# A state-space block and a window layer on eight cores: fp32 taps for two convolution tiles, a new start-up and tail

## The chip, the cores and the metric

The kernel runs on eight cores of one Trainium2 chip. Each core does one image of the batch by itself; no core waits for another. The time is device microseconds of the slowest core. TensorE is called PE in the rows, VectorE DVE, ScalarE ACT, GpSimd POOL; SP queues DMAs.

## The reference

The input is 8 images of 192 channels and 48 x 48 pixels, fp32. Layer 0 is the one that changes:

```python
xin, z = split(x_hwc @ in_proj_w.T)                       # 384 channels each
u = silu(depthwise_conv3x3(xin, conv_w) + conv_b)         # padding 'SAME'
dt_low, Bp, Cp = split(u @ x_proj_w.T)                    # 12, 16, 16
delta = softplus(dt_low @ dt_proj_w.T + dt_proj_b)
h_t = exp(delta_t * A) * h_{t-1} + delta_t * u_t * B_t    # over 2304 pixels, 16 states
y_t = sum_s(h_t[s] * C_t[s]) + u_t * D_param
out = (layernorm(y) * ln_g + ln_b) * silu(z)
fused = fuse_w @ (out_proj_w @ out) + fuse_b
x1 = x + instance_norm(fused)                             # over all pixels of a channel
```

Layer 1 makes windows of its input, multiplies them by a sedenion weight, projects, and ends in an MLP. It follows the instance norm of layer 0, and none of its code changes.

## The kernel before, in words

The 384 inner channels are three tiles of 128 (m = 0, 1, 2), the 2304 pixels six chunks of 8 rows (384 pixels). A function `emit(n)` of each engine writes its instructions of step n, with 16 sub-steps s in it; n runs from −2 to 7. In step n the scan of chunk n is done (kind "S" in the table `when`), together with the convolution, x_proj and dt of chunk n+1 ("A"), the input projection of chunk n+2 ("X") and the output of chunk n−1 ("O"). So n = −2 and −1 are the start-up, n = 0 to 5 the six scans, and n = 6 (`NS`) the tail of layer 0. The order on each engine is written out by hand through the `s ==` conditions; there is no scheduler. An instruction waits on semaphores whose counts the class `Count` works out from such events. PSUM is named by use: two banks `far`, one each `gather` and `cps`, and the `fill` banks, which the list `uses` hands out in turn; `use` lets TensorE wait until the one before in a bank has been read.

One state s of a chunk: ScalarE writes the decays exp(delta * A) of three tiles into PSUM (L686), POOL the drives delta * u * B (L867), VectorE scans tiles 0 and 1, scales state s−1 by C (L939), and scans tile 2 (L949); TensorE spreads C over the partitions (L467) and adds and transposes the products in nine matmuls (L472, `gather_up`); POOL scales the third tile (L842).

The convolution of a tile is done on TensorE with diagonal matrices: a tap is a 128x128 matrix with the tap's weights on its diagonal, and the pixels are read with an offset in a padded room. Operands are split in two parts in the fast type fp32r, so a tap is three matmuls of 398 columns (L398) and a tile is 27. ScalarE writes the high part of a tile (L591, `take_xin`), VectorE the low one (L892, `x_low`, from the bank and the high part). The 27 matmuls are cut in slices that stand between the gathers: tile 1 at s = 0, 1, tile 2 at s = 2 to 4, tile 0 later for the next chunk. ScalarE adds the bias (L608, `take_conv`) at s = 0, 2 and 5 for tiles 0, 1, 2; at s = 5 it goes on with silu of u and of the gate (L652, L657), with a table load on either side, and then the decays of s = 6. TensorE does x_proj (L411) at s = 6, VectorE takes the low part of its rows (L1026, `low_low`) at s = 8, and dt (L421) follows.

Start-up, in the order of TensorE: input projection of chunk 0 (L383, L384), its three tiles of convolution, x_proj, `merge_out` (fuse_w times out_proj_w, L363 and L364), x_in of tile 0 for chunk 1, dt. VectorE makes the diagonals (L908) for all three tiles, copies the merged weights (`take_out_weights`, L929), adds the delta's parts (L956), makes the first drive (L968, in `first_inputs`) and then the low parts of chunk 1. ScalarE stores the rows of B and C (L787 to L791), which DMAs broadcast.

Layernorm of a chunk: VectorE's statistics (L1035, L1038) at s = 6, four small POOL operations (L825 to L831, `row_scales`) at s = 7, ScalarE's normalise (L598) at s = 8, transposes back (L429), affine (L631), gate, out_proj with the merged weights (L439 to L448). In the tail nothing else hides that chain. There `warm_up` (L356) puts matmuls without use ahead of the transposes, and the three transposes share banks with each other's reads.

## Time and profile before

| | |
|---|---|
| median of 3 runs | 750.06 us (749.51 to 750.12) |
| the profiled execution | 746.56 us |
| its span, core 7 | 744.7 us |
| spans of cores 0 to 7 | 734.2, 744.6, 742.3, 744.3, 743.5, 734.2, 733.1, 744.7 |
| PE busy | 635.8 us (85%) |
| DVE busy | 520.6 us (70%) |
| POOL busy | 412.0 us (55%) |
| ACT busy | 389.6 us (52%) |

The span reaches from the first to the last instruction of the slowest core. Layer 0 fills it up to 474.6 us, layer 1 the rest, so a share of the whole span says little on a stage. A matmul of fp32 operands stands in the trace as two records, one of fp32r operands as one. The records of matmuls overlap, as they are pipelined: what one costs is the distance to the next, not its duration. A row that says "x2" merges two instructions.

### The profile page before, as it was taken

To read this page: it belongs to the slowest core of one execution; us is meant where nothing else is said; L and a number is where in the kernel's file an instruction comes from. 1 tells how busy PE (TensorE), PEld (TensorE's weight loads), DVE (VectorE), ACT (ScalarE), POOL (GpSimd) and SP (SyncE) were. 2 spreads that over 40 slices of the span, in tenths; PEclk is the share of its full clock that TensorE was granted. 3 is DMA by queue.
4 is the path that set the end of the run, shared out by engine and by line. 5 is a ranking of instruction groups with operands and counts; after the bars stand their busy time and mean duration, and the time that the engine had idled before them with its cause. 6 is when DMAs were issued, how large, how long until landed. Compare 5 with 4: busy or idle time off the path is not lost. (4 is left out here: it accounts for less than half of the span.)

```text
span 744.7 us, 10801 instructions; the slowest of 8 cores (733.1 to 744.7 us)
## 1 busy us (share of the span) xinstructions
PE 635.8 (85%) x3872; PEld 533.1 (72%) x3872; DVE 520.6 (70%) x826; ACT 389.6 (52%) x761; POOL 412.0 (55%) x287
## 2 busy tenths in 40 slices
PE   8978879779967978896675678779999999999998
PEld 5767458457845865593455565569999999999997
DVE  6189899999999999998799995386233333342434
ACT  2367665786687778666855754345133123132243
POOL 1069879889987999898699893385000000000000
PEclk9999899999999999999867678889999999999999
DMA  8144323322332333247523310300000000000000
GB/s 173 12 126 111 96 90 111 87 91 85 108 94 88 95 103 92 72 116 184 152 77 112 88 43 1 95 1 1 2 13 1 13 13 1 13 14 1 13 1 25
DMA packets 38693, 48.67 MB, mean 65 GB/s; under 512 B 7152, under 2 KB 37872, under 8 KB 38384
## 3 DMA queue, kind: packets, MB, share of 16 engines
q1 hardware_dynamic: 35520, 44.36, 21.8%
q10 hardware_dynamic: 3120, 3.62, 1.7%
q8 instruction: 31, 0.51, 0.3%
q14 instruction: 22, 0.18, 0.1%
HBM read 45.90 MB, written 2.06 MB: 64 GB/s over the span
## 5 line engine op out<-in xcount | busy, mean ns | idle before, releaser
L867 POOL TENSOR_TENSOR drive<-du,brow 128x1152 f32<-128x1152 f32 x95 | 252.1, 2655 | 38.8 <-DVE du L960 38.8
L949 DVE TENSOR_TENSOR_SCAN hst<-far,carry,drive 128x384 f32<-128x384 f32 x160 | 155.2, 1001 | 7.2 <-ACT far L686 7.1
L686 ACT ACTIVATE far<-delta,aneg 128x384 f32<-128x384 f32 x192 | 110.7, 585 | 70.8 <-DVE hst L949 63.1
L472 PE MATMUL gather<-ident,prod 128*128 128x128 f32 x864 | 125.1, 296 | 21.8 <-ACT gather L686 21.4
L472 PEld LDWEIGHTS gather<-ident,prod 128*128 128x128 f32 x864 | 111.2, 154 | 31.5 <-issue 28.3
L1347 PE MATMUL wps<-xm,weights 128*128 128x144 f32 x768 | 129.1, 291 | 1.0 <-POOL tpm L1275 0.8
L842 POOL TENSOR_TENSOR prod<-hst,crow 128x384 f32<-128x384 f32 x96 | 98.2, 1023 | 41.1 <-DVE hst L949 23.9
L1251 POOL TENSOR_SCALAR trs<-tmv 96x3 f32<-96x3 f32 x16 | 4.0, 253 | 205.7 <-DVE tmv L1561 205.1
L1347 PEld LDWEIGHTS wps<-xm,weights 128*128 128x128 f32 x768 | 108.0, 192 | 3.8 <-POOL tpm L1275 1.7
L467 PE MATMUL cps<-low,pick_r 128*128 128x384 f32 x96 | 48.1, 501 | 56.4 <-DVE prod L939 51.8
L939 DVE TENSOR_TENSOR prod<-hst,cps 128x768 f32<-128x768 f32 x96 | 89.1, 928 | 3.0 <-DVE hst L949 3.0
L398 PE MATMUL fill<-xin_high,weights_r 128*128 128x398 f32 x324 | 90.6, 356 | 0.0
L949 DVE TENSOR_TENSOR_SCAN hst<-gather,carry,drive 128x384 f32<-128x384 f32 x80 | 79.4, 993 | 6.9 <-PE gather L472 6.9
L467 PEld LDWEIGHTS cps<-low,pick_r 128*128 128x128 f32 x96 | 19.2, 200 | 87.7 <-DVE prod L939 77.5
L1457 ACT ACTIVATE neg<-wps 128x144 f32<-128x144 f32 x24 | 7.0, 292 | 140.2 <-PE wps L1347 140.2
L686 ACT ACTIVATE gather<-delta,aneg 128x384 f32<-128x384 f32 x96 | 56.1, 585 | 21.6 <-DVE hst L949 21.2
L1575 DVE TENSOR_TENSOR ypre<-wps,neg 128x144 f32<-128x144 f32 x24 | 7.4, 307 | 81.3 <-ACT neg L1457 81.3
L398 PEld LDWEIGHTS fill<-xin_high,weights_r 128*128 128x128 f32 x324 | 59.6, 192 | 0.4 <-issue 0.4
L398 PE MATMUL fill<-weights_r 128*128 128x398 f32 x162 | 56.6, 349 | 0.0
L1347 PE MATMUL wps<-tpp,weights 128*128 128x144 f32 x212 | 43.6, 288 | 0.0
L1347 PE MATMUL wps<-tpm,weights 128*128 128x144 f32 x172 | 35.4, 288 | 0.0
L1347 PEld LDWEIGHTS wps<-tpp,weights 128*128 128x128 f32 x212 | 33.4, 191 | 0.0
(212 smaller groups left out, 1143.3 us busy)
## 6 DMA issues: line engine op xcount, KB each, us to landing
brow<-rows_dram SPq DMA_DIRECT2D x96, 192.0 KB, 3.0
crow<-crows_dram SPq DMA_DIRECT2D x96, 192.0 KB, 3.2
out_dram<-x_a SPq DMA_DIRECT2D x8, 144.0 KB, 1.8
weights<-wmm_dram ACTq DMA_DIRECT2D x1, 1024.0 KB, 8.8
weights<-wkt_dram ACTq DMA_DIRECT2D x1, 1024.0 KB, 11.7
x_a<-x_dram SPq DMA_DIRECT2D x1, 936.0 KB, 8.1
out_dram<-x_b SPq DMA_DIRECT2D x8, 72.0 KB, 2.0
weights<-wmt_dram ACTq DMA_DIRECT2D x1, 512.0 KB, 13.4
```

What stands on the lines that cost most here:

```text
L398: last = nc.tensor.matmul(o[:, 0:RUN], diag[part == 1][:, m, tap, :], xin_flat[part == 2][:, m, dy * WIDE + dx:dy * WIDE + dx + RUN], star ...
L467: nc.tensor.matmul(cps[:, 0:TC], pick_r[:, ST + s:ST + s + 1].broadcast_to([P, P]), low[:, par, :], start=True, stop=True).then_inc(c_spre ...
L472: return nc.tensor.matmul(gather_flat[:, bass.ts(b, P)], src[:, b % ND, bass.ts(b // ND, P)], ident[:], is_transpose=True, start=(s == "ud ...
L686: nc.scalar.activation(decay[m], delta[:, par, m, :], ACT.Exp, scale=aneg[:, m, s:s + 1]).then_inc(decayed.sem, 1)
L842: nc.gpsimd.tensor_tensor(prod[:, slot(n, s), ND - 1], hst[:, s % RING, ND - 1], crow[:, state % RING, :], ALU.mult).then_inc(pooled.sem, 1)
L867: nc.gpsimd.tensor_tensor(drive[:, t % RING], du[:], brow[:, t % RING, :].unsqueeze(1).broadcast_to([P, ND, TC]), ALU.mult).then_inc(drive ...
L939: nc.vector.tensor_tensor(prod[:, slot(n, s), 0:2], hst[:, s % RING, 0:2], cps[:, 0:TC].unsqueeze(1).broadcast_to([P, 2, TC]), ALU.mult).t ...
L949: nc.vector.tensor_tensor_scan(hst[:, s % RING, m, :], decay[m], drive[:, s % RING, m, :], carry[:, s, m:m + 1] if n.off else 0.0, ALU.mul ...
L1251: nc.gpsimd.tensor_scalar(trs[:, r, 0], tmv[:, r, :, 1], EPS, 1.0, ALU.add, ALU.mult).then_inc(tve.sem, 1)
L1347: last = nc.tensor.matmul(wps[:, t, bass.ts(int(minus), WT)], w, x, start=(e == 0), stop=(e == len(todo) - 1))
L1457: nc.scalar.activation(neg[:, t, :], wps[:, t, WT:2 * WT], ACT.Copy).then_inc(neg_set.sem, 1)
L1575: nc.vector.tensor_tensor(ypre[:, t, :], wps[:, t, 0:WT], neg[:, t, :], ALU.subtract).then_inc(ypre_set.sem, 1)
```

## The change

- Tiles 1 and 2 of the convolution, for chunks 1 to 5 (done in steps n = 0 to 4), are nine fp32 matmuls a tile in place of 27 in fp32r. `take_xin` writes them in plain fp32, and VectorE's `x_low` of these tiles goes. The slices become 4, 4, 1 taps of tile 1 at s = 0, 1, 2 and 1, 4, 4 taps of tile 2 at s = 2, 3, 4; `take_conv` of tile 1 moves from s = 2 to s = 3. POOL makes the fp32 diagonals in the start-up, those of tile 1 once the first chunk's convolution of it is done. Tile 0 stays as it was.
- The first chunk's tile 2 is convolved by VectorE, straight from PSUM: one tensor_scalar and eight scalar_tensor_tensor, each waiting for the one before (`third_of_first`). Its diagonals and its low part aren't made. ScalarE and x_proj take the tiles of that chunk in the order 0, 2, 1.
- In step −1 `merge_out` comes after dt, at s = 8, and `take_out_weights` at the end of s = 8. `take_xin` of tile 0 goes from s = 10 to 8, its `x_low` from s = 13 to 8.
- Of `row_scales` only the power stays on POOL (`deviations`). VectorE adds epsilon at s = 6 and computes the shift at the end of s = 7, after a wait for the power.
- In the tail the transposes go to the banks far 0, far 1 and gather 0, and `warm_up` has ten matmuls at s = 2 in place of seven there and one at s = 11.

```diff
+        xin_whole, xin_high = ctx.enter_context(in_two_types(nc, "xin_high", ROOM))
+        xin = [xin_high,
...
+        whole_flat = xin_whole[:].rearrange("p m r w -> p m (r w)")
+        diag_whole = shared.weights[:, EARLY // 2:EARLY].rearrange("p (m t c) -> p m t c", m=ND, t=9)
...
-                     (-1, "dt2"): ("far", 1)}
+                     (-1, "dt2"): ("far", 1), (NS, "back0"): ("far", 0), (NS, "back1"): ("far", 1), (NS, "back2"): ("gather", 0)}
...
+        def in_parts(n, m):
+
+
+            return m == 0 or n.off == -2
...
+                if earlier and (earlier[0].off, earlier[1]) == (-2, "xin2"):
+                    pe.wait_ge(third_set, 9)
...
+                if not in_parts(n if m == 0 else n.shift(-1), m):
+                    for tap in range(first, end):
+                        last = nc.tensor.matmul(o[:, 0:RUN], diag_whole[:, m, tap, :], whole_flat[:, m, bass.ds(tap // 3 * WIDE + tap % 3, RUN)],
+                                                start=(tap == 0), stop=(tap == 8))
+                    if end == 9:
+                        last.then_inc(filled.sem, 1)
+                    return
...
-                for m in range(ND):
+                for i, m in enumerate(FIRST_ORDER if n.off < 0 else range(ND)):
                     if n.off < 0:
-                        pe.wait_ge(u_first, m + 1)
-                    elif m == 0:
+                        pe.wait_ge(u_first, i + 1)
+                    elif i == 0:
                         pe.wait_ge(u_set.sem, u_set.after(n, "u"))
-                    last = nc.tensor.matmul(o[0:LOW, 0:TC], xpw[:, m, :], u[:, m, :], start=(m == 0), stop=(m == ND - 1))
+                    last = nc.tensor.matmul(o[0:LOW, 0:TC], xpw[:, m, :], u[:, m, :], start=(i == 0), stop=(i == ND - 1))
...
-            CONV1, CONV2, CONV0 = (0, 13, CONV), (0, 7, 20, CONV), (0, 15, 21, CONV)
+            CONV1, CONV0 = (0, 13, CONV), (0, 15, 21, CONV)
+            WHOLE1, WHOLE2 = (0, 4, 8, 9), (0, 1, 5, 9)
...
-                    if n.off == NS and s in (2, 11):
+                    if n.off == NS and s == 2:
                         pe.wait_ge(zpre_set.sem, zpre_set.after(n.shift(-1), "1"))
-                        warm_up(7 if s == 2 else 1, win_a)
-                    if A and s < 2:
+                        warm_up(10, win_a)
+                    if A and n.off < 0 and s < 2:
                         conv(n, 1, CONV1[s], CONV1[s + 1])
-                    if A and 2 <= s < 5:
-                        conv(n, 2, CONV2[s - 2], CONV2[s - 1])
+                    if A and n.off >= 0 and s < 3:
+                        conv(n, 1, WHOLE1[s], WHOLE1[s + 1])
+                    if A and n.off >= 0 and 2 <= s < 5:
+                        conv(n, 2, WHOLE2[s - 2], WHOLE2[s - 1])
                     if S and s == 5:
                         z_in(n, 0)
                     if A and s == 6:
                         x_proj(n)
-                    if n.off == -1 and s == 6:
-                        merge_out()
...
+                        merge_out()
...
-                if A and s in (0, 2, 5):
-                    m = (0, 2, 5).index(s)
-                    take_conv(n, m)
...
-                if X and s == 8 and not early:
+                if X and s == 8:
...
+            def whole_taps(m):
+
+                if m == 1:
+                    pool.wait_ge(filled.sem, filled.after(At(-1), "conv1"))
+                for border in (0, SIDE + 1):
+                    nc.gpsimd.memset(xin_whole[:, m, :, border:border + 1], 0.0)
+                nc.gpsimd.tensor_tensor(diag_whole[:, m], ident[:].unsqueeze(1).broadcast_to([P, 9, P]),
+                                        cw[:, m].unsqueeze(2).broadcast_to([P, 9, P]), ALU.mult).then_inc(whole_set, 1)
+
+            whole_taps(2)
+            pool.wait_ge(whole_set, 1)
+            whole_taps(1)
...
-            def row_scales(n):
-
-
-                pool.wait_ge(mv_set.sem, mv_set.after(n, "x"))
-                nc.gpsimd.tensor_scalar(rstd[:, 0, :], mv[:, :, 1], EPS, 1.0, ALU.add, ALU.mult).then_inc(veps_set.sem, 1)
-                nc.gpsimd.tensor_scalar(rstd[:, 2, :], mv[:, :, 0], -1.0, 1.0, ALU.mult, ALU.mult).then_inc(veps_set.sem, 1)
+            def deviations(n):
+
                 pool.wait_ge(veps_set.sem, veps_set.after(n, "x"))
                 pool.wait_ge(half_set, 1)
                 nc.gpsimd.tensor_tensor(rstd[:, 1, :], rstd[:, 0, :], mhalf[:], ALU.pow).then_inc(rstd_set.sem, 1)
-                pool.wait_ge(rstd_set.sem, rstd_set.after(n, "x"))
-                nc.gpsimd.tensor_tensor(rstd[:, 3, :], rstd[:, 1, :], rstd[:, 2, :], ALU.mult).then_inc(shift_set.sem, 1)
...
-            for m in range(ND):
+            for m in range(2):
...
+            def third_of_first():
+
+
+                n, m = At(-2), 2
+                dve.wait_ge(filled.sem, filled.after(n, f"xin{m}"))
+                dve.wait_ge(low_in, 16 * len(low_loads))
+                x = bank(n, f"xin{m}")[:, 0:TH].rearrange("p (r w) -> p r w", w=SIDE)
+                y = pre[:, m, :].rearrange("p (r w) -> p r w", w=SIDE)
+                for i, tap in enumerate((1, 4, 7, 0, 3, 6, 2, 5, 8)):
+                    dy, dx = tap // 3, tap % 3
+                    w, rows = cw[:, m, tap:tap + 1], slice(dy, dy + ROWS)
+                    if i == 0:
+                        nc.vector.tensor_scalar(y, x[:, rows], w, vecs[:, 0, m:m + 1], ALU.mult, ALU.add).then_inc(third_set, 1)
+                        continue
+                    to, of = slice(int(dx == 0), SIDE - int(dx == 2)), slice(int(dx == 2), SIDE - int(dx == 0))
+                    dve.wait_ge(third_set, i)
+                    nc.vector.scalar_tensor_tensor(y[:, :, to], x[:, rows, of], w, y[:, :, to], ALU.mult, ALU.add).then_inc(third_set, 1)
+
+            third_of_first()
...
-                    if X and n.off >= 0 and s in (9, 13, 14):
-                        x_low(n, (9, 13, 14).index(s))
-                    if n.off == -1 and s in (13, 14):
-                        x_low(n, s - 13)
+                    if X and n.off >= 0 and s == 9:
+                        x_low(n, 0)
...
+                        dve.wait_ge(mv_set.sem, mv_set.after(n, "x"))
+                        nc.vector.tensor_scalar(rstd[:, 0, :], mv[:, :, 1], EPS, None, ALU.add).then_inc(veps_set.sem, 1)
...
+                    if O and s == 7:
+                        dve.wait_ge(rstd_set.sem, rstd_set.after(n, "x"))
+                        nc.vector.scalar_tensor_tensor(rstd[:, 2, :], mv[:, :, 0], -1.0, rstd[:, 1, :], ALU.mult, ALU.mult).then_inc(shift_set.sem, 1)
...
-                    if n.off == 0 and s == 1:
-                        x_low(At(-1), ND - 1)
-                    if n.off == -1 and s == 7:
-                        take_out_weights()
                     if n.off == -1 and s == 8:
+                        x_low(n, 0)
                         for m in range(ND):
                             dve.wait_ge(abs_set.sem, abs_set.after(n, f"{m}"))
                             nc.vector.tensor_scalar(delta[:, nxt, m], bank(n, f"dt{m}")[:, 0:TC], vecs[:, 1, m:m + 1], 0.0,
                                                     ALU.add, ALU.max).then_inc(dt_set.sem, 1)
+                        take_out_weights()
```

## Rows read from the trace of the kernel before

**Rows 1.** The spans of the cores, with the mean clock granted to TensorE.

```profile
core 3: 744.3 us, clock 0.938
...
core 7: 744.7 us, clock 0.936
```

**Rows 2.** Stages of core 7: bounds, length, busy time by engine (instructions), clock, DMA.

```profile
0.00:45.20 45.20, 37.65 (x134) 25.23 (x135) 21.03 (x42) 18.31 (x31) 5.72 (x9) 1.00 0.47 95
...
181.30:249.00 67.70, 55.89 (x304) 42.87 (x303) 64.75 (x78) 49.43 (x93) 61.40 (x38) 0.97 0.32 95
```

**Rows 3.** VectorE waits, 113 to 450 us: who for whom; total, times, longest.

```profile
DVE hst L949 <- ACT far L686: 7.1, 6, 2.8
DVE hst L949 <- PE gather L472: 6.9, 8, 1.2
```

**Rows 4.** TensorE in time, start-up: start, duration, instruction, count, idle time before.

```profile
11.98 0.97 PE L383 MATMUL far<-x_a,win_a 128*128 128x480 f32 x2
12.78 0.97 PE L384 MATMUL far<-x_b,win_b 128*128 128x480 f32 x2
...
21.73 0.52 PE L398 MATMUL fill<-xin_high,weights_r 128*128 128x398 f32 x2
...
22.27 0.53 PE L398 MATMUL fill<-xin_high,weights_r 128*128 128x398 f32 x2
...
29.14 2.15 PE L411 MATMUL fill<-u,xpw 128*64 128x384 f32 x6 [0.67 <-ACT pre L608]
...
34.34 1.07 PE L383 MATMUL cps<-x_a,win_a 128*128 128x480 f32 x2
...
35.68 0.89 PE L421 MATMUL fill<-low,dtw_r 128*128 128x384 f32 x2
```

**Rows 5.** ScalarE in order of time, start-up.

```profile
23.58 0.58 ACT L608 ACTIVATE pre<-fill,vecs 128x384 f32<-128x384 f32 x1 [3.77 <-PE fill L398]
...
31.32 0.48 ACT L787 ACTIVATE brows<-fill 32x384 f32<-32x384 f32 x1 [0.38 <-PE fill L411]
```

**Rows 6.** VectorE in order of time, start-up.

```profile
14.44 1.35 DVE L908 TENSOR_TENSOR weights_r<-ident,cw_h 128x1152 fp32r<-128x1152 f32 x1
...
19.06 0.62 DVE L921 SCALAR_TENSOR_TENSOR dtw_r<-dtw_r,parts,yt 128x384 fp32r<-128x384 f32 x1
...
32.20 0.55 DVE L1026 TENSOR_TENSOR low<-fill,low 64x384 fp32r<-64x384 f32 x1 [12.43 <-ACT low L788]
...
39.82 1.03 DVE L956 TENSOR_TENSOR delta<-delta,pre 128x384 f32<-128x384 f32 x2 [1.11 <-ACT pre L669]
...
44.03 0.65 DVE L892 TENSOR_TENSOR weights_r<-cps,xin_high 128x480 fp32r<-128x480 f32 x1
...
45.16 0.94 DVE L949 TENSOR_TENSOR_SCAN hst<-far,drive 128x384 f32<-128x384 f32 x1
```

**Rows 7.** POOL in order of time, start-up.

```profile
42.89 8.96 POOL L867 TENSOR_TENSOR drive<-du,brow 128x1152 f32<-128x1152 f32 x3 [38.82 <-DVE du L960]
```

**Rows 8.** TensorE in order of time, chunk 2.

```profile
200.47 0.34 PE L398 MATMUL fill<-weights_r 128*128 128x398 f32 x1
```

**Rows 9.** ScalarE in order of time, chunk 2.

```profile
201.35 0.56 ACT L608 ACTIVATE pre<-fill,vecs 128x384 f32<-128x384 f32 x1
```

**Rows 10.** VectorE in order of time, chunk 2.

```profile
207.37 1.92 DVE L949 TENSOR_TENSOR_SCAN hst<-far,carry,drive 128x384 f32<-128x384 f32 x2 [0.41 <-ACT far L686]
```

**Rows 11.** Core 6 in order of time, chunk 0.

```profile
85.85 2.65 POOL L867 TENSOR_TENSOR drive<-du,brow 128x1152 f32<-128x1152 f32 x1
...
87.39 2.33 DVE L1006 TENSOR_TENSOR delta<-delta,pre 128x1152 f32<-128x1152 f32 x1 [0.69 <-ACT pre L671]
```

**Rows 12.** TensorE of core 7 in order of time, tail.

```profile
461.29 0.80 PE L429 MATMUL fill<-ident,yt 128*128 128x128 f32 x3 [2.50 <-ACT yt L598]
...
466.49 6.65 PE L448 MATMUL fill<-og,wout 128*128 128x384 f32 x12 [0.81 <-issue]
```

**Rows 13.** TensorE of core 3 in order of time, tail.

```profile
469.04 4.11 PE L448 MATMUL fill<-og,wout 128*128 128x384 f32 x12 [0.81 <-issue]
```

More of the change, by code:

```diff
@@ L241, in layer0 @@
         carried = count("carried", [(f"{s}", "S", 1) for s in range(1, ST, 2)])
-        xin_set = count("xin_set", [(f"{m}", "X", 1) for m in range(ND)])
-        xlow_set = count("xlow_set", [(f"{m}", "X", 1) for m in range(ND)])
-        pre_set = count("pre_set", [(f"{m}", "A", 1) for m in range(ND)])
+        xin_set = count("xin_set", [("0", "X", 1), ("1", "X", 1), ("2", "Y", 1)])
+        xlow_set = count("xlow_set", [("0", "X", 1), ("1", "F", 1)])
+        pre_set, third_set = count("pre_set", [("0", "A", 1), ("1", "A", 1), ("2", "U", 1)]), sem("third_set")
         u_set = count("u_set", [("u", "U", 1)])
@@ L368, in use @@
                 earlier = before_it(n, name)
-                for c, event in readers(earlier[1]) if earlier else []:
+                if earlier and (earlier[0].off, earlier[1]) == (-2, "xin2"):
+                    pe.wait_ge(third_set, 9)
+                    return bank(n, name)
+                for c, event in readers(*earlier) if earlier else []:
                     pe.wait_ge(c.sem, c.after(earlier[0].shift(1) if earlier[1] in ("conv0", "out1") else earlier[0], event))
@@ L389, in conv @@
                 if first == 0:
-                    if n.off < 0:
+                    if n.off < 0 and in_parts(n if m == 0 else n.shift(-1), m):
                         pe.wait_ge(diag_set, m + 1)
                     pe.wait_ge(xin_set.sem, xin_set.after(n if m == 0 else n.shift(-1), f"{m}"))
-                    pe.wait_ge(xlow_set.sem, xlow_set.after(n if m == 0 else n.shift(-1), f"{m}"))
+                    if in_parts(n if m == 0 else n.shift(-1), m):
+                        pe.wait_ge(xlow_set.sem, xlow_set.after(n if m == 0 else n.shift(-1), f"{m}"))
+                    elif n.off == 0:
+                        pe.wait_ge(whole_set, 3 - m)
+                if not in_parts(n if m == 0 else n.shift(-1), m):
[5 more added lines that the diff above has]
+                    return
                 for k in range(first, end):
@@ L484, in gather_up @@
                         pe.wait_ge(mergedone, ND)
-                        pe.wait_ge(xlow_set.sem, xlow_set.after(n.shift(-1), "2"))
+                        pe.wait_ge(xin_set.sem, xin_set.after(n.shift(-1), "2"))
                 else:
@@ L704, in take @@
                     take_out(n.shift(-1), 1)
-                if A and s in (0, 2, 5):
-                    m = (0, 2, 5).index(s)
-                    take_conv(n, m)
+                if A and s in (0, 3, 5):
+                    m = (0, 3, 5).index(s)
+                    if early:
+                        m = FIRST_ORDER[m]
+                    if not (early and m == 2):
+                        take_conv(n, m)
                     if early:
@@ L728, in take @@
                     softplus_log(n)
-                if X and s == 10 and early:
-                    take_xin(n, 0)
                 if S and s == 10:
@@ L738, in take @@
                     take_back(n, s - 11)
-                if X and s in (12, 13):
+                if X and s in (12, 13) and (n.off, s) != (-2, 13):
                     take_xin(n, s - 11)
@@ L854, in emit @@
                     if O and s == 7:
[L855 removed]
+                        deviations(n)
                     if O and s == 14 and n.off < NS:
```

28 lines of the change are left out of this document (14 added, 14 removed).

## The prediction, made before the result was known

> **What bounds the kernel now.** I read four views, in this order. First the spans of the cores [rows 1]: core 7 ends last at 744.7 us, core 3 only 0.4 us before it, so both have to get shorter. The profiled execution took 746.56 us, 1.9 more than its span; the median of the runs is 750.06, 3.5 above it. I work in spans of one execution and take the difference off the median.
>
> Then busy time by stage [rows 2]. In the start-up (0 to 45.2 us) no engine is full: TensorE 37.65, VectorE 21.03, so a chain of hand-overs bounds it. In a chunk (181.3 to 249) VectorE is busy for 64.75 of 67.70 us, TensorE for 55.89: VectorE's order of scans sets the pace and TensorE has some 12 us to spare over the chunk, though not at each place. The tail, after the last scan, is such a chain again.
>
> Third, VectorE's waits from chunk 1 to the last [rows 3]: 14 us in all wait for ScalarE's decays or TensorE's gathers. Last, the order of time at the places that the diff touches.
>
> **The start-up.** Tap matmuls leave every 0.18 us (three records in 0.54) [rows 4], so the third tile's 27 cost 4.9 us, and they stand between the second tile and x_proj, which starts at 29.14, after ScalarE has read the third tile's bank, and takes 2.15. Without them x_proj waits last for the second tile's silu. ScalarE's bias of that tile begins at 23.58 [rows 5]; with a silu of about the same length behind it, u is there near 24.7. By then the first two pairs of x_proj are done, in the new order, and the last pair (a third of 2.15, and the drain) ends near 25.8. The low rows leave ScalarE from 26.0 where they left from 31.32 [rows 5]: −5.3 us.
>
> dt waits for low_low, before at 32.20 + 0.55 = 32.75 [rows 6], so then at 27.45. But merge_out (from x_proj's end at 31.29 to the x_in at 34.34, 3.1 us) and that first x_in stood ahead of dt on TensorE, which started at 35.68 [rows 4]. With the merge behind it dt starts at 27.55: −8.1 us in all. The delta's last step goes from 39.82 to 31.7 [rows 6]. The merge will run 28.2 to 31.3 and its copies end at 31.7 on VectorE, level with that, so it costs at most some tenths. take_xin 0 (0.57) now precedes dt's abs on ScalarE, and x_low 0 precedes delta on VectorE; both run while TensorE merges or ScalarE computes exp and ln. From 39.82 to 45.16 the work stays the same except for two x_lows from 44.03, 1.13 us, which go (one moved earlier, one left out). First scan: 45.16 − 8.1 − 1.1 = 35.95, so **−9.2 us**.
>
> What replaces conv2 is hidden: VectorE leaves out two diag products (1.35 each, the pair that begins at 14.44 [rows 6]) and one x_low, and does one tensor_scalar and eight multiply-adds from PSUM. The nearest row of the same operation took 0.62 [rows 6] on 128x384; with rows of 47 columns and a wait on the one before each I take 0.66, 0.55 to 0.9 as ends: about 20.3 us at its end (18.9 to 23). Beyond 24.7, less two pairs of x_proj, it would delay the path; the upper end stands at that point. VectorE's small casts, now before 20.2, end near 23 behind it; low_low needs them at 27. POOL does the whole taps in its 38.82 us of idle [rows 7]. The loads of brow are issued when the low rows have been stored, so they come 5.3 us earlier too, while the first drive is 8.1 us earlier: 2.8 us of whatever slack they have is used up; I take it that they still come first.
>
> **Chunk 0.** The leftover x_low of tile 2 (0.6 between the first scans) and the two at s=13 and 14 go: −1.7. Its waits for conv0 at s=3 to 6 stay within the chunk and move with it; I take −0.2 more: **−1.9** (−2.5 to −1).
>
> **Whole taps, chunks 0 to 4.** An fp32 matmul shows as two records; with 480 columns a pair takes 0.80 us (11.98 to 12.78) [rows 4]. By its columns 398 cost 0.67. Nine are 6.06 us against 27 x 0.182 = 4.92: +1.14 a tile, **TensorE +2.3 us a chunk** (ends: −1.6 a tile if a whole pair went out like a pair of split ones, 0.36; +6 a tile at half the clock). On VectorE two x_lows a chunk vanish, 0.57 each, for chunks 1 to 3, and none for chunk 4.
>
> What is late next is at s=5. Tile 2's last matmul begins at 200.47 and ends with the slice; ScalarE's bias at 201.35 follows its decay without a wait [rows 8, 9], half a microsecond after the tap. With both tiles slower and x_proj's neighbours unmoved the last tap ends 1.9 us later. So ScalarE waits some 1.15 us, and u, the gate's silu, two table loads and the next decay, all behind it on ScalarE, come 1.15 later; VectorE's scan at 207.37 already waits 0.41 for that decay [rows 10]. That is +1.15 a chunk. At the end of the chunk the gather's queue on TensorE bounds the first scans of the next one, so of the two x_lows only one is gained. Chunks 1 to 3: +1.15 − 0.57 + 0.12 = +0.7 each; chunk 4: +1.27. Together **+3.4** (−1 to +9).
>
> VectorE's longest wait for a gather is 1.2 us [rows 3], in each chunk behind x_proj, which runs after TensorE has stood idle at s=5. A longer wait at s=5 lengthens that idle time; in the base case this gap stays as it is.
>
> **Row scales.** Four small POOL operations become one. VectorE gets two of 128x3. Its operations on 128x384 take 0.55 to 0.62 [rows 6], so each lies between 0 and 0.55; I take 0.2 as an estimate. The first falls in the wait at s=6, the second behind the scan of s=7, where it waits for POOL's power. Queued behind it on VectorE are all scans of s=8. Nearest evidence of trouble: on core 6 VectorE's add of two inputs from SBUF took 2.33 us [rows 11], in the time of a POOL drive, against 1.35 for VectorE's product of the same size [rows 6]; and POOL's first three drives took 8.96, 2.99 each [rows 7]. So a tiny operation may wait for the rest of a drive, at most 2.99. I take +0.13 in chunks 1 to 4, **+0.5** together, and **+0.9** in chunk 5, where no wait hides the first (0 to +13 for all).
>
> The Trainium skill ("SBUF — State Buffer", "SBUF: two separate sides") says that VectorE and GpSimd share a port pair under an exclusive lock; the loser blocks. The row on core 6 agrees in kind. By that rule each second small operation would cost a remaining drive, 1.5 us on the mean: +7.5 over five chunks in place of 1.4. It is weighed as part of rival C, whose price is worked out from rows.
>
> **Tail.** From the first back-transpose (461.29) to out_proj (466.49) TensorE takes 5.20 us because each bank waits for ScalarE's read [rows 12]. With three banks it is 3 x 0.80 and the 0.81 of issue, 3.2, less some overlap: −2.3. out_proj took 6.65 at half the clock on core 7, 4.11 on core 3 at the full one [rows 12, 13]. The longer warm-up stands right before the transposes, and no wait breaks the run of matmuls after it, so I take the full clock: −2.5 on core 7, nothing on core 3. Row scales there: 0 (−0.3 to +0.2). **−4.8 on core 7, −2.3 on core 3.** Layer 1 has no changed instruction: 0, ±2 for its clock.
>
> **Sum.** Core 7: −9.2 − 1.9 + 3.4 + 0.5 + 0.9 − 4.8 = −11.1, so 733.6. Core 3 gains 2.5 less, −8.6: 744.3 − 8.6 = 735.7. Core 3 now ends last, and the slowest span falls by 9.0. Off the median: 750.06 − 9.0 = **741.1 us**.
>
> **Rivals.** *B, whole taps are cheap.* If the pair of a tap goes out like a pair of f32r ones, 0.36, a tile costs 3.3 in place of 4.9 us: TensorE is relieved by 3.3 us a chunk, nothing is late at s=5, both x_lows are gained. Then +3.4 becomes about −3.4, and chunk 0's waits shrink by some 2: 741.1 − 8.8 = 732.3. Against it: pairs with 480 columns take 0.80 [rows 4].
>
> *C, the chunks give back more.* The longer idle time at s=5 leaves half the clock through gather and x_proj, or the second small operation is held by a drive: each 1.2 to 1.5 us. One of them in four chunks is +5: 746.1. For it: the late gather [rows 3], core 6 [rows 11]. Against it: the pace of TensorE before s=5 only gets denser.
>
> *D, slower.* Whole taps at half the clock. If TensorE falls to 1.2 GHz while it does the 18 taps, they take 24.2 us in place of 12.1; 55.89 + 2.3 + 12.1 = 70.3 us passes the chunk's 67.70, and TensorE becomes the bound with gathers that stand behind taps: 2.6 us by the sum and some 1 by order, 3.6 a chunk in five chunks, in place of +0.7: 741.1 + 14.5 = 755.6. It decides for slower from 1.8 us a chunk beyond my sum. For it: half the clock does occur here (6.65 against 4.11) [rows 12, 13]. Against it: there it follows idle time, and the taps are dense work.
>
> *E, it doesn't do what it says.* The start-up stays tied to something that I take as hidden: the third tile on VectorE ends after 27 us, or the merge's copies hold back the deltas; 4 to 5 us of the 9.2 are lost while the chunks give back 5: about 750.
>
> **How the numbers follow.** Forecast 0.60, B 0.12, C 0.15, D 0.08, E 0.05. The range reaches halfway through B and past C: 733 to 747; the forecast's own is 737.5 to 744.5. Some 0.2%, 1.5 us, is what a measurement can tell from no change. Faster: forecast, B and nearly all of C, 0.86; within: most of E and a little of C, 0.05; slower: D and a little of E, 0.09.
>
> **What would show it.** First scan near 36 us and x_proj's last pair near 25: start-up right. Tap pairs 0.67 apart: cost right; 0.36 is B, 1.3 is D. A ScalarE wait for the conv ahead of its bias at s=5, and about 1.5 us of VectorE's idle time before the scan of s=6: the give-back right. The second small operation at 0.2 us: no lock. L448 at 4.1 on all cores, begun some 2.3 us sooner after the first transpose: tail right. Wrong altogether if the first scan stays beyond 40, or a chunk grows by over 2 us.

## The result, and the profile after

| | before | after |
|---|---|---|
| median | 750.09 us (749.51 to 750.18) | 739.34 us (739.0, 737.6, 739.67 and 809.22) |
| the profiled execution | 746.56 us | 739.0 us |
| span of the slowest core (core 7) | 744.7 us | 737.2 us |

The ratio is 0.9852, with a 95% interval of 0.9834 to 0.9871: faster by 1.5%. In some executions of either kernel the cores of one die run at a lower granted clock and take longer, so the one of 809.22 us is left out of the ratio, and stage times of experiment 9, whose profiled execution had two such cores, are medians of its cores. The forecast was 741.1 us with a range of 733 to 747. Stage by stage it fits less well than that number.

The next table is worked out from the order of time of VectorE on each core. The marks are the first scan, the statistics of layernorm at s=6 of each step (the start of L1035 before, L1089 after), and the last statistics of fn_a (L986, L1042). Layer 1 is the rest of the span.

| stage | core 7, before | core 7, after | change | forecast for core 7 | change, mean of the cores |
|---|---|---|---|---|---|
| start-up, to the first scan | 45.2 | 35.5 | −9.6 | −9.2 | −8.3 |
| chunk 0, to s=6 of chunk 1 | 92.0 | 90.1 | −1.9 | −1.9 | −1.2 |
| s=6 of chunk 1 to s=6 of chunk 4 | 203.9 | 207.6 | +3.7 | +2.5 | +2.6 |
| s=6 of chunk 4 to s=6 of chunk 5 | 72.4 | 75.9 | +3.5 | +1.4 | +2.3 |
| chunk 5, to the statistics of the tail | 42.1 | 44.5 | +2.4 | +0.9 | +1.9 |
| tail | 17.5 | 11.7 | −5.8 | −4.8 | −4.4 |
| layer 1 | 271.6 | 271.8 | +0.2 | 0 | +0.4 |
| span | 744.7 | 737.2 | −7.5 | −11.1 | −6.8 |

**The start-up after**, core 7: TensorE, then ScalarE, VectorE and POOL, each in order of time (start, duration, instruction, count, idle time before).

```profile
23.08 2.16 PE L438 MATMUL fill<-u,xpw 128*64 128x384 f32 x6
...
27.22 0.59 PE L448 MATMUL fill<-low,dtw_r 128*128 128x384 f32 x2 [0.18 <-DVE low L1080]
...
27.83 0.49 PE L377 MATMUL gather<-og 128*128 128x192 f32 x2
...
30.84 1.07 PE L400 MATMUL fill<-x_a,win_a 128*128 128x480 f32 x2
```

```profile
23.19 0.58 ACT L637 ACTIVATE pre<-fill,vecs 128x384 f32<-128x384 f32 x1 [1.21 <-PE fill L425]
...
25.64 0.48 ACT L817 ACTIVATE brows<-fill 32x384 f32<-32x384 f32 x1
```

```profile
7.43 3.17 DVE L945 TENSOR_TENSOR weights_r<-ident,cw_h 128x1152 fp32r<-128x1152 f32 x1
...
15.58 0.67 DVE L962 TENSOR_SCALAR pre<-far,yt,vecs 128x384 f32<-128x384 f32 x1
16.28 5.14 DVE L966 SCALAR_TENSOR_TENSOR pre<-far,yt,pre 128x384 f32<-128x384 f32 x8
...
26.52 0.55 DVE L1080 TENSOR_TENSOR low<-fill,low 64x384 fp32r<-64x384 f32 x1 [2.95 <-ACT low L818]
...
31.23 1.02 DVE L1012 TENSOR_TENSOR delta<-delta,pre 128x384 f32<-128x384 f32 x2
...
35.55 0.96 DVE L1005 TENSOR_TENSOR_SCAN hst<-far,drive 128x384 f32<-128x384 f32 x1
```

```profile
7.26 2.12 POOL L843 TENSOR_TENSOR weights<-ident,yt 128x1152 f32<-128x1152 f32 x1
...
23.37 2.17 POOL L843 TENSOR_TENSOR weights<-ident,yt 128x1152 f32<-128x1152 f32 x1
```

Read them against [rows 4 to 7]: the rows of B leave ScalarE at 25.64 where they left at 31.32, dt begins at 27.22 where it began at 35.68, and the merge runs behind it, to 30.84. The third tile on VectorE ends at 21.4, before ScalarE's bias of the second at 23.19, so it is hidden.

**Chunk 1 after**, core 7: TensorE, ScalarE, VectorE and POOL from s=1 to s=8.

```profile
116.34 2.84 PE L416 MATMUL fill<-xin_high,weights 128*128 128x398 f32 x8
...
130.31 2.15 PE L499 MATMUL gather<-ident,prod 128*128 128x128 f32 x9 [4.02 <-ACT gather L715]
132.39 4.10 PE L438 MATMUL fill<-u,xpw 128*64 128x384 f32 x6
```

```profile
123.05 0.58 ACT L637 ACTIVATE pre<-fill,vecs 128x384 f32<-128x384 f32 x1 [1.07 <-PE fill L416]
```

```profile
127.57 0.17 DVE L1095 TENSOR_SCALAR rstd<-mv 128x3 f32<-128x3 f32 x1
129.09 1.93 DVE L1005 TENSOR_TENSOR_SCAN hst<-far,carry,drive 128x384 f32<-128x384 f32 x2 [1.36 <-ACT far L715]
...
133.62 1.05 DVE L1100 SCALAR_TENSOR_TENSOR rstd<-mv,rstd 128x3 f32<-128x3 f32 x1
134.58 1.00 DVE L1005 TENSOR_TENSOR_SCAN hst<-far,carry,drive 128x384 f32<-128x384 f32 x1
137.12 1.02 DVE L1005 TENSOR_TENSOR_SCAN hst<-gather,carry,drive 128x384 f32<-128x384 f32 x1 [1.54 <-PE gather L499]
```

```profile
131.18 0.88 POOL L868 TENSOR_TENSOR rstd<-rstd,mhalf 128x3 f32<-128x3 f32 x1
132.01 2.63 POOL L904 TENSOR_TENSOR drive<-du,brow 128x1152 f32<-128x1152 f32 x1
```

The same place in the kernel before, TensorE of core 7:

```profile
140.64 2.15 PE L472 MATMUL gather<-ident,prod 128*128 128x128 f32 x9 [2.87 <-ACT gather L686]
142.72 2.74 PE L411 MATMUL fill<-u,xpw 128*64 128x384 f32 x6
```

Eight records of whole taps take 2.84 us, one alone 0.50, so they leave every 0.33 us and a tap costs 0.67, as forecast. ScalarE's bias at s=5 waits 1.07 for the last of them (forecast 1.15; before it didn't wait, [rows 9]). The scan of s=6 waits 1.36 for the decay behind it, against 0.41 [rows 10], and the small addition of 0.17 is hidden ahead of that wait. The small multiply-add (L1100) took 1.05 us and ends at 134.67; POOL's drive ends at 134.64. TensorE stands idle for 4.02 us ahead of the gather, 1.15 more than before, as forecast; but x_proj behind it then takes 4.10 us at a granted clock of 0.50 (1.2 GHz), where it took 2.74 at 0.78.

**The waits of VectorE after**, 100 to 442 us (who waited for whom: total, times, longest):

```profile
DVE hst L1005 <- ACT far L715: 13.0, 6, 4.4
DVE hst L1005 <- PE gather L499: 7.9, 8, 1.5
```

Against [rows 3] the waits for decays have nearly doubled; the longest, 4.4 us, lies in chunk 4 and has another cause than the taps (experiments 9 and 10).

**The tail after**, TensorE and VectorE of core 7:

```profile
452.25 6.62 PE L370 MATMUL cps<-win_a 128*128 128x384 f32 x20
459.27 0.87 PE L456 MATMUL far<-ident,yt 128*128 128x128 f32 x6 [0.41 <-ACT yt L627]
459.98 0.49 PE L456 MATMUL gather<-ident,yt 128*128 128x128 f32 x3
461.34 4.11 PE L475 MATMUL fill<-og,wout 128*128 128x384 f32 x12 [0.86 <-DVE og L1038]
```

```profile
465.45 0.56 DVE L1042 BATCH_NORM_STATS2 fst<-fn_a 128x6 f32<-128x384 f32 x1 [3.21 <-ACT fn_a L667]
```

From the first transpose to out_proj 2.07 us in place of 5.20, and out_proj 4.11 in place of 6.65 [rows 12]. All eight cores now take 11.7 us for the tail; before, four took 14.7 and four 17.5.

### The profile page after: what moved, and what is told of

It is laid out like the page before. It is cut to its first block and busy times, and to the rows that moved or that the text cites. A ratio compares the mean times of both kernels' runs of the same rounds, so it can differ in the third digit from the quotient of the medians.

```text
span 737.2 us, 10568 instructions; the slowest of 8 cores (731.4 to 737.2 us)
## 1 busy us (share of the span) xinstructions
PE 637.9 (87%) x3759; PEld 514.7 (70%) x3759; DVE 524.4 (71%) x834; ACT 388.5 (53%) x759; POOL 411.2 (56%) x275
## 5 line engine op out<-in xcount | busy, mean ns | idle before, releaser
L1005 DVE TENSOR_TENSOR_SCAN hst<-far,carry,drive 128x384 f32<-128x384 f32 x160 | 155.3, 1001 | 13.1 <-ACT far L715 13.0
L494 PE MATMUL cps<-low,pick_r 128*128 128x384 f32 x96 | 53.0, 552 | 52.4 <-DVE prod L995 52.4
L416 PE MATMUL fill<-xin_high,weights 128*128 128x398 f32 x180 | 64.3, 497 | 0.0
L416 PEld LDWEIGHTS fill<-xin_high,weights 128*128 128x128 f32 x180 | 32.4, 190 | 18.9
L425 PE MATMUL fill<-xin_high_r,weights_r 128*128 128x398 f32 x126 | 34.4, 354 | 0.0
```

The lines of the kernel that those rows point to most:

```text
L416: last = nc.tensor.matmul(o[:, 0:RUN], diag_whole[:, m, tap, :], whole_flat[:, m, bass.ds(tap // 3 * WIDE + tap % 3, RUN)], start=(tap == ...
L425: last = nc.tensor.matmul(o[:, 0:RUN], diag[part == 1][:, m, tap, :], xin_flat[part == 2][:, m, dy * WIDE + dx:dy * WIDE + dx + RUN], star ...
L494: nc.tensor.matmul(cps[:, 0:TC], pick_r[:, ST + s:ST + s + 1].broadcast_to([P, P]), low[:, par, :], start=True, stop=True).then_inc(c_spre ...
L1005: nc.vector.tensor_tensor_scan(hst[:, s % RING, m, :], decay[m], drive[:, s % RING, m, :], carry[:, s, m:m + 1] if n.off else 0.0, ALU.mul ...
```

## The experiments

All stage times below are means of the eight cores in one profiled execution unless another thing is said, and the changed kernel is the one to compare with unless it says before. "From s=6 to s=12" reaches from the statistics at s=6 to the start of VectorE's addition of the delta (L1062 in the changed kernel, L1006 before). The kernel before ran beside each experiment, with medians of 748.99 to 750.89 us, and times of two experiments are compared through their ratios to it.

**1 and 2. The order of dt and the merge,** alone in the kernel before (this diff), and undone in the changed kernel (its reverse).

```diff
-                    if n.off == -1 and s == 6:
-                        merge_out()
                     if n.off == -1 and s == 8:
                         dt(n, 2, 1 - par)
+                        merge_out()
```

> The kernel before with one part of the change: merge_out behind dt on TensorE, its copies behind the deltas on VectorE. Theory (the start-up's two savings add up): dt waits for low_low alone, so the first scan comes 2.8 us earlier than in the kernel before on each core (core 7 of the profile before: 45.2, mean of the cores 43.6), 40.8 on the mean. Rival (the two savings overlap, the order of dt only pays once conv2 is gone): under 1 us.

> The changed kernel with merge_out ahead of dt again, all else as changed. Theory: the first scan moves from 35.2 (mean of the cores) to about 38.1, 2.9 later, which leaves 5.5 for the third tile on VectorE and the x_lows. Rival (overlap): the first scan stays within 1 us of 35.2.

Alone it brought the first scan from 43.59 to 40.13, 3.5 us earlier (742.38 us in one run); undone it put it at 37.83, 2.6 later than 35.25. Part of these differences arises ahead of the convolution, where the order plays no part: TensorE's first convolution matmul began at 11.64 before, and in these two runs at 11.06 and 12.41. From that matmul to the first scan the times are 31.95 before, 29.07 with the new order alone, 25.42 with it undone and 22.54 after: 2.9 us either way. So it pays with and without the third tile on TensorE, and the savings add up.

**3. The third tile back on TensorE.**

```diff
-        FIRST_ORDER = (0, 2, 1)
+        FIRST_ORDER = (0, 1, 2)
+                    if A and n.off < 0 and 2 <= s < 5:
+                        conv(n, 2, CONV2[s - 2], CONV2[s - 1])
-            for m in range(2):
+            for m in range(ND):
-            third_of_first()
```

> The changed kernel with the first chunk's third tile back on TensorE (27 matmuls, its diagonals and low part on VectorE, order 0, 1, 2); dt stays ahead of the merge. Theory (the third tile is worth the length of its matmuls): the first scan moves from 35.2 (mean of the cores) to 40.5, 5.3 later. With the dt order (2.6 in the run that undid it) and the x_lows the three parts then make up the 8.3 us of the start-up. Rival (the parts overlap): under 4 us later.

The first scan came at 39.62, 4.4 later (743.15 us in one run). Here too the convolution began at another time, 11.46 where it begins at 12.71 after the change; from its first matmul to the first scan it is 28.16 us, so the third tile is worth 5.6, near the 5.3 that was expected. Of the 9.4 us between 31.95 and 22.54 the order is 2.9 and the third tile 5.6; the 0.9 that is left is about the price of the two x_lows (1.13 in the forecast), which no run isolates. Only 8.3 of the 9.4 arrive at the first scan, as the convolution begins 1.1 later than before.

**4. Row scales on POOL again.**

```diff
-                        nc.vector.tensor_scalar(rstd[:, 0, :], mv[:, :, 1], EPS, None, ALU.add).then_inc(veps_set.sem, 1)
...
-                        nc.vector.scalar_tensor_tensor(rstd[:, 2, :], mv[:, :, 0], -1.0, rstd[:, 1, :], ALU.mult, ALU.mult).then_inc(shift_set.sem, 1)
...
-                        deviations(n)
+                        row_scales(n)
```

> The changed kernel with all four row-scale operations on POOL again. Theory: VectorE's multiply-add at s=7 (1.02 to 1.05 us in chunks 1, 2, 3 and 5, against 0.14 beside an idle POOL in chunk 4) waits for the end of POOL's drive; where VectorE waits for a gather right behind it, the wait takes the loss up. So the chunk 5 stage (statistics of chunk 5's step to those of the tail) shrinks by 0.9 on each core, and chunks 1 to 3 by 0.3 to 1.3 in sum; 1 to 2 us faster than the changed kernel. Rival (the operation itself costs 1 us and moving it to POOL delays POOL's drives by as much): no gain, within 0.5 us.

The times, 736.41 to 744.36 (ratio to before 0.984, 0.9762 to 0.9918), do not tell it from the changed kernel. The stages do. Chunk 5 took 42.16 where it took 44.05: 1.9 less, twice what was expected. From s=6 to s=12 chunks 1 to 3 took 26.03, 25.51 and 25.36 against 26.13, 25.74 and 25.29: 0.26 less in sum, just under the expected 0.3 to 1.3. TensorE and VectorE of core 7 in chunk 1, where x_proj takes the 4.10 us that it takes in the changed kernel, show why:

```profile
132.44 4.10 PE L438 MATMUL fill<-u,xpw 128*64 128x384 f32 x6
```

```profile
137.19 1.02 DVE L1010 TENSOR_TENSOR_SCAN hst<-gather,carry,drive 128x384 f32<-128x384 f32 x1 [2.54 <-PE gather L499]
```

Without the small operation the scan waits 2.54 for its gather; with it, on the same core and chunk of the changed kernel, 1.54, and it begins at 137.19 or 137.12, the same time. TensorE sets when the gather is done, so whatever VectorE loses ahead of it comes out of that wait. In chunk 5 there is no x_proj and no such wait. The tail got 0.3 longer (12.00).

**5. Tiles 1 and 2 in parts again.**

```diff
         def in_parts(n, m):
-            return m == 0 or n.off == -2
+            return True
-                    if X and n.off >= 0 and s == 9:
-                        x_low(n, 0)
+                    if X and n.off >= 0 and s in (9, 13, 14):
+                        x_low(n, (9, 13, 14).index(s))
```

> The changed kernel with tiles 1 and 2 in three fp32r parts again for all chunks (27 matmuls a tile, x_low on VectorE, bias of tile 1 at s=2); the start-up, row scales and tail stay as changed. VectorE makes the third tile's diagonals in its idle time before low_low. Theory: whole taps give back about 1.15 us at s=5 in chunks 1 to 4 and gain about 0.6 at the end of chunks 0 to 3, so without them ScalarE's bias at s=5 waits no more, the wait of the scan of s=6 falls from 1.36 to about 0.4, the stages from chunk to chunk grow by 0.6 each, and the kernel is 1 to 4 us faster than the changed one. Rival (whole taps pay, the give-back at s=5 has another cause, such as the new operation on VectorE at s=6): the wait stays, and the kernel is 2 us slower than the changed one.

735.68 us (ratio to before 0.9796, 0.9715 to 0.9877, which overlaps the changed kernel's, so the time alone decides nothing). VectorE of core 5, the same two scans of chunk 2:

```profile
196.20 1.93 DVE L1005 TENSOR_TENSOR_SCAN hst<-far,carry,drive 128x384 f32<-128x384 f32 x2 [0.21 <-ACT far L713]
...
202.91 1.02 DVE L1005 TENSOR_TENSOR_SCAN hst<-gather,carry,drive 128x384 f32<-128x384 f32 x1 [0.23 <-PE gather L499]
```

The wait at s=6, 1.36 in the changed kernel, is down to 0.21, though VectorE still has its new operation there: it came from the whole taps. From s=6 to s=12 the chunks 1 to 3 take 24.16, 24.11 and 24.11, the 24.5 to 24.1 of before; the stages behind them grow by 0.53 to 0.56, one x_low. So whole taps cost 2.0, 1.6 and 1.2 us in these stages and give 0.55 back in each. The last is the wait that was forecast; the first two are more, as x_proj behind the wait then ran at the lower clock on most cores (above; at the full one it took 2.16 in the start-up). On core 1, after the same idle time of 4.02 us, it took 2.77 in chunk 1 and the scan behind it waited 0.17, not 1.54.

**6. One whole tile.**

```diff
         def in_parts(n, m):
-            return m == 0 or n.off == -2
+            return m != 1 or n.off == -2
-            WHOLE1, WHOLE2 = (0, 4, 8, 9), (0, 1, 5, 9)
+            WHOLE1, CONV2 = (0, 4, 8, 9), (0, 5, 18, CONV)
```

> The changed kernel with whole taps for tile 1 alone; tile 2 in three fp32r parts with its x_low on VectorE at s=14. TensorE then has 1.1 us a chunk more than in the kernel before, in place of 2.3. Theory (the give-back starts where the last tap passes ScalarE's decay, half a microsecond late at most): ScalarE's wait at s=5 falls from 1.07 to 0 to 0.4, the stage from the statistics of s=6 to s=12 of chunks 1 to 3 from 26.1, 25.7, 25.3 to 24.1 to 24.9, and the stages behind them stay near 43.4; faster than the changed kernel by 3 to 4 us, and than the three-part version by 0 to 1.5. Rival (either tile costs half of the give-back): stages of 25.1, 24.9, 24.7, 1.5 to 2 us faster than the changed kernel.

733.48 us (ratio 0.9787, 0.9769 to 0.9804), by the ratios about 5 us less than the changed kernel; 24.09, 24.28 and 24.14 from s=6 to s=12, and 43.77 in the rest of each chunk (43.34 in the changed kernel). With 1.1 us more on TensorE nothing is late; with 2.3 the scans are. The cost has a threshold, it isn't a price for each tap.

**7 and 8. The tail: old banks, old warm-up.**

```diff
-                     (-1, "dt2"): ("far", 1), (NS, "back0"): ("far", 0), (NS, "back1"): ("far", 1), (NS, "back2"): ("gather", 0)}
+                     (-1, "dt2"): ("far", 1)}
```

> The changed kernel with the last transposes in their old banks (each waits for ScalarE's read of the one before); the ten warm-up matmuls at s=2 stay. Theory: the tail stage (statistics of the tail to the last statistics of fn_a), 11.7 us on all cores in the changed kernel, grows by the waits, 2.3 us, and out_proj stays at 4.1 us where the waits are too short to cost the clock: 14.0. Rival: with the waits back TensorE falls to half its clock before out_proj, as on four cores before: 16.5 or more on some cores.

```diff
-                    if n.off == NS and s == 2:
+                    if n.off == NS and s in (2, 11):
                         pe.wait_ge(zpre_set.sem, zpre_set.after(n.shift(-1), "1"))
-                        warm_up(10, win_a)
+                        warm_up(7 if s == 2 else 1, win_a)
```

> The changed kernel with the old warm-up, seven matmuls at s=2 and one at s=11; the three banks stay. Theory (the clock of the tail is held by the longer warm-up): TensorE stands idle some 2.5 us ahead of the transposes, and out_proj takes 6.6 in place of 4.1 us on half of the cores or more: tail stage 14.2 there. Rival (the waits between the transposes alone dropped the clock before): 11.7 on all cores.

Neither expectation was met alone. With the old banks the tail took 13.7 us on three cores (2.0 for the waits, out_proj at 4.1) and 15.1 to 16.7 on five: waits and clock. With the old warm-up it took 11.7 on two cores and 12.8 to 13.1 on six. On four of these the transposes ran at a granted clock of 0.51 to 0.52 and took 3.2 us up to out_proj in place of 2.07; on two the clock fell later, and out_proj took 5.4. TensorE of core 3, old banks and then old warm-up:

```profile
460.72 0.55 PE L456 MATMUL fill<-ident,yt 128*128 128x128 f32 x3 [0.76 <-ACT og L660]
462.03 0.55 PE L456 MATMUL fill<-ident,yt 128*128 128x128 f32 x3 [0.76 <-ACT og L660]
463.38 4.11 PE L475 MATMUL fill<-og,wout 128*128 128x384 f32 x12 [0.81 <-issue]
```

```profile
458.95 0.55 PE L456 MATMUL far<-ident,yt 128*128 128x128 f32 x3 [2.35 <-ACT yt L627]
...
461.02 5.44 PE L475 MATMUL fill<-og,wout 128*128 128x384 f32 x12
```

The banks are worth 3.2 us on the mean (14.88 against 11.71), of which 2.0 are the waits and 1.2 the clock; the warm-up is worth 0.9 (12.64).

**9 and 10. Chunk 4 and the weight loads of layer 1.** In chunk 4 ScalarE issues the four loads of layer 1's weights, and then the stores of the rows. ScalarE's queue on core 7 of the changed kernel:

```profile
338.19 5.55 ACTq L334 DMA_DIRECT2D weights<-wtt_dram  x1
346.24 4.93 ACTq L820 DMA_DIRECT2D rows_dram<-brows  x1
```

and VectorE, which waits behind both:

```profile
344.84 1.02 DVE L1005 TENSOR_TENSOR_SCAN hst<-far,carry,drive 128x384 f32<-128x384 f32 x1 [4.40 <-ACT far L715]
345.77 0.14 DVE L1100 SCALAR_TENSOR_TENSOR rstd<-mv,rstd 128x3 f32<-128x3 f32 x1
352.31 1.93 DVE L1005 TENSOR_TENSOR_SCAN hst<-far,carry,drive 128x384 f32<-128x384 f32 x2 [3.14 <-ACT far L715]
```

(Beside an idle POOL the multiply-add takes 0.14.) Neither the taps nor the row scales account for it: from s=6 of chunk 4 to s=6 of chunk 5 it took 74.7 us with all tiles in three parts (experiment 5), 73.9 with the row scales on POOL (experiment 4), and 74.1 in the changed kernel. By the time of each core's own span, the cores reached s=6 of this chunk within 2.2 us of each other after the change, and within 5.4 before. The three that came first needed 28.2 to 28.4 us from s=6 to s=12, the three that came last 31.9 to 32.1.

```diff
-                if n.off == NS - 2 and s == 6:
-                    load(act, next_loads, next_in)
+                if n.off == NS - 2 and s in (8, 10, 12, 14):
+                    load(act, [next_loads[(s - 8) // 2]], next_in)
```

> The changed kernel with layer 1's four weight loads issued one at a time on ScalarE's queue, at s = 8, 10, 12 and 14 of chunk 4, in place of all at s=6. Theory (what chunk 4 lost beyond the give-back is ScalarE standing in the issue of a load while the queue is full, longer where all cores ask at once; the stage from s=6 to s=12 of chunk 4 took 28.2 to 32.1 us, later cores more): the stage falls to 25.3 to 27 on all cores, the row stores take under 1 us to issue, and the kernel is 2 to 5 us faster. Rival (the loads only move and stall the later decays as long): the sum of the stages of chunk 4 and 5 stays within 1 us.

> The kernel before with layer 1's four weight loads spread over s = 8, 10, 12 and 14 of chunk 4, nothing else. Theory (ScalarE's stand in the issue of the loads was there before the change, and the change only let more cores meet in it): the stage from s=6 to s=12 of chunk 4 falls from 27.8 on the mean (25.8 to 30.8) to about 23.5, on all cores alike, and the kernel is 3 to 7 us faster than before. Rival (the stand comes with the change): under 2 us.

In the changed kernel the loads one at a time gave 730.13 us (ratio 0.9743, 0.9726 to 0.976), by the ratios about 8 us less, where 2 to 5 were expected. Chunk 4 from s=6 to s=12 took 24.59 against 30.26, and chunk 5 42.88 against 44.41, as out_proj at its end had the full clock earlier (below). ScalarE's queue on core 3:

```profile
341.07 0.31 ACTq L820 DMA_DIRECT2D rows_dram<-brows  x1
...
367.69 0.55 ACTq L334 DMA_DIRECT2D weights<-wtt_dram  x1
```

In the kernel before they gave 743.93 us (ratio 0.993, 0.9904 to 0.9957), with 23.84 against 27.79 from s=6 to s=12. So the time that ScalarE is held in the issue was there before, 4.0 us on the mean (4.3 by the medians), and it is longer with the change (5.7 by the medians); the rest of that chunk grew by 1.2. That the cores' being closer together lengthened it is argued from the order of arrival, not shown.

**11 and 12. The repairs together.** The shift goes to POOL, so that VectorE's small multiply-add beside the drive is gone:

```diff
                         nc.vector.tensor_scalar(rstd[:, 0, :], mv[:, :, 1], EPS, None, ALU.add).then_inc(veps_set.sem, 1)
+                        nc.vector.tensor_scalar(rstd[:, 2, :], mv[:, :, 0], -1.0, None, ALU.mult).then_inc(veps_set.sem, 1)
...
-                        nc.vector.scalar_tensor_tensor(rstd[:, 2, :], mv[:, :, 0], -1.0, rstd[:, 1, :], ALU.mult, ALU.mult).then_inc(shift_set.sem, 1)
...
+                nc.gpsimd.tensor_tensor(rstd[:, 3, :], rstd[:, 1, :], rstd[:, 2, :], ALU.mult).then_inc(shift_set.sem, 1)
```

> The changed kernel with three repairs: whole taps for tile 1 alone, the shift of the row scales on POOL (VectorE only adds epsilon and negates the mean at s=6), and the spread weight loads. Theory: the gains add up, as they lie in different stages: 730.1 with the loads spread, less 3 for the give-back of chunks 1 to 3 and 0.9 for chunk 5: 726 us; chunk 5's stage 42.1. Rival (the chunks' gains are given back by the clock or by cores that wait for each other's loads): 729 or more.

> The same with tiles 1 and 2 both in three fp32r parts. Theory (one whole tile is the best share: it saves an x_low a chunk and makes nothing late): 0 to 1.5 us slower than the version with one whole tile. Rival (TensorE's time is worth more than VectorE's x_low): 1 us or more faster than it.

727.02 us with one whole tile (ratio to before 0.9703, 0.969 to 0.9717) and 726.43 with none (0.9694, 0.968 to 0.9708): the intervals overlap, so one whole tile is worth nothing measurable, and the expected advantage did not show. Chunk 5 takes 42.3 in both. Either is by the ratios 11 to 12 us faster than the changed kernel and 22 to 23 than the kernel before, and the second has no whole tap in it.

## Why the prediction came out as it did

**Start-up, right on core 7, with one collision missed.** The third tile's multiply-adds cost 0.64 each (forecast 0.66), its path ended at 21.4 (forecast 20.3, within its ends), and each later point came 0.3 to 0.5 us before its forecast (dt 27.22 for 27.55, deltas 31.23 for 31.7, first scan 35.55 for 35.95). The parts are shown by the experiments 1 to 3. What the prediction took as free is POOL's part, the whole taps "in its 38.82 us of idle": POOL's first diagonals run beside VectorE's first, which then take 3.17 us in place of 1.35. Core 7 hides it. On six cores TensorE waits 0.73 to 1.20 us ahead of the first convolution matmul for the low part that VectorE makes behind them (last section). On the mean of the cores the convolution begins 1.1 us later than before (0.5 of it because x_in itself began later), and the gain is 8.3 us where core 7 has 9.6.

**Chunk 0, right on core 7 by luck.** The sum has the wait at s=5 for chunks 1 to 4 alone, but the whole taps of chunk 1 are done in chunk 0: its scan of s=6 waited 2.79 us for the decay, where it waited 1.28 before and waits 1.28 with all tiles in parts (experiment 5). On the mean of the cores the stage fell by 1.2 us, not 1.9.

**Whole taps, right in price and place, short in size.** The tap's 0.67, the wait at s=5 and the single x_low gained in chunks 1 to 3 came as worked out. The term of 1.15 us plus 0.12 a chunk measured 2.0, 1.6 and 1.2 in chunks 1 to 3 (experiment 5): the sentence that failed is that the gap behind x_proj "stays as it is". On core 7 the scan behind x_proj of chunk 1 waited 1.54 where the longest such wait was 1.2 [rows 3], after a small operation of 1.05 that should have shortened it; x_proj ran at a granted clock of 0.50. That is rival C's first mechanism, in some chunks and not in all. The rows of core 7 also hid that the gap was no constant before: on core 3, chunk 1, x_proj ran at 0.52 and the scan waited 2.46.

**Row scales, wrong in the sharing out.** I took 0.13 a chunk in chunks 1 to 4. The operation took 1.00 to 1.05 us in chunks 1 to 3, which is rival C's second mechanism, and it cost next to nothing, as the wait for the gather absorbed it (experiment 4): so its price was missed and the cover too. The Trainium skill ("SBUF — State Buffer", "SBUF: two separate sides") says that of VectorE, with two inputs in SBUF, and GpSimd the one that starts first keeps the shared port pair for its whole instruction, and the other blocks; L1100's end at 134.67 beside the drive's at 134.64, and its 0.14 without a drive, agree. In chunk 5, where nothing absorbs it, 0.9 was forecast and 1.9 given back. About half of that is the operation: 1.06 us of it lie ahead of the scans of s=12. The other half is out_proj of chunk 4 at the end of chunk 5: TensorE of core 7 and then of core 0 in the changed kernel, and VectorE of core 7, which waits behind it:

```profile
443.37 3.98 PE L466 MATMUL fill<-og,wout 128*128 128x384 f32 x6
```

```profile
441.38 2.46 PE L466 MATMUL fill<-og,wout 128*128 128x384 f32 x6
```

```profile
415.69 1.02 DVE L1100 SCALAR_TENSOR_TENSOR rstd<-mv,rstd 128x3 f32<-128x3 f32 x1
...
447.62 0.95 DVE L995 TENSOR_TENSOR prod<-hst,cps 128x768 f32<-128x768 f32 x1 [2.19 <-issue]
```

Six of eight cores look like core 7; on core 0 that product waited 0.67 us, not 2.19. With the row scales on POOL and with the loads spread it was gone on nearly all cores; why the full clock comes later in the one case than in the other stays open.

**Chunk 4, a term that the sum lacked.** Forecast +1.4 (whole taps and row scales), measured +2.3 on the mean and +3.5 on core 7, and neither taps nor row scales account for it: it is the issue on ScalarE's queue (experiments 9 and 10). Those waits stood in the profile before; I took them as constant, and they weren't.

**Tail, right in its parts, short by 1.0.** Three banks without waits and the full clock on all cores came as forecast; the transposes and the issue ahead of out_proj took 2.07 in place of my 2.9 after the overlap. I gave all of the clock's part to the longer warm-up; the experiments 7 and 8 give 0.9 us of the mean to it and 1.2 to the banks.

**The sum.** Core 7 was to end at 733.6 and ended at 737.2; core 3 was to end last at 735.7, and ended at 735.9, not last. The slowest span fell by 7.5 us, not 9.0. That the forecast of 741.1 is within 2 us of the median is owed in part to luck: the two medians lie 10.75 apart, 3.2 more than the spans of the two profiled executions.

The rivals: B is excluded by the tap's 0.67, D by the same (1.3 at half the clock). Both mechanisms of C were there, each at part of its price. Of E nothing showed.

## What to carry to other kernels

A cost on an engine that isn't the bottleneck has a threshold: 1.1 us more of matmuls a chunk vanished in the slack ahead of ScalarE's bias, 2.3 made the scans behind it 1.2 to 2.0 us late, more than the 1.15 of the wait itself where the longer idle time also cost the clock. An idle engine isn't free either: POOL's first diagonals, put into its idle time, held up VectorE's, and on six cores TensorE waited behind those. Before pricing a delay on the bottleneck engine, look for the next wait behind it: a delay ahead of a wait that another engine sets is free, and the same delay in a stage without one is paid in full. And a wait that the sum leaves out as constant (here for a DMA queue) is worth a try by itself: spreading four loads brought the changed kernel about 8 us more, and the whole change 10.75.

## What the runs showed of the hardware that was not expected

- A VectorE product of two operands in SBUF took 3.17 us in place of 1.35 when POOL's product began 0.17 us ahead of it: from 7.43 it ran to 10.60, 1.22 after POOL's end at 9.38. On all eight cores it took 3.17 or 3.18. On core 7 it cost nothing, since the first pair of x_in's matmuls took 1.94 us there (1.04 on core 0) and the convolution followed x_in without a wait; on core 0 TensorE waited for the low part (L929) that stands behind the diagonals on VectorE:

```profile
13.01 0.60 PE L425 MATMUL fill<-xin_high_r,weights_r 128*128 128x398 f32 x2 [0.73 <-DVE weights_r L929]
```

  In the six runs where the two engines' first diagonals meet, no core's convolution begins less than 5.75 us after its first x_in matmul; in the eight where they don't, VectorE's take 1.36 and 4.53 is the least.
- An issue on ScalarE's DMA queue held ScalarE itself for 4.9 to 5.6 us on core 7, in the fourth of four large loads and in the store behind them; the same store issued ahead of them took 0.31.
